# Attention scores in 64-row tiles over two PSUM banks, with one shared bank for the transposed probabilities

## The chip, the cores and the metric

The kernel runs on one core of a Trainium2 chip. The metric is the time of one execution on the device in microseconds (us). An execution is profiled once; its own time and its span (first to last instruction) stand below beside the median of the unprofiled runs. All engine times are from that one profiled execution.

## The reference, cut to what matters

```python
# x: (8, 128, 128): 8 batches of 128 tokens with 128 channels, all float32
c  = cond(x, itok_B_0_2)                  # 3 shared + 2 picked MLPs 128->512->128 per batch, mixed by a gate
# attention 1: 16 heads of 64, no mask
q, k, v = c @ Wq, c @ Wk, c @ Wv          # (8, 128, 16, 64) each
scores  = einsum('bqhd,bkhd->bhqk', q, k) * 64 ** -0.5
x = x + einsum('bhqk,bkhd->bqhd', softmax(scores), v).reshape(8, 128, 1024) @ Wo + bo
a = cond2(x, itok_B_0_8)                  # adapter 128->32->128 and layernorm per batch
# attention 2: layernorm, 16 heads of 8, causal, then layernorm and a mixture of
# 8 experts 128->256->128 with the two best by a router (exact gelu), all on a
x = x + ffn(a)
```

## The kernel before

The program is written by hand for the five engines, each with its own instruction list and semaphores. It has one loop over 14 **steps**; step s works on several batches at once: it projects batch s+1 (queries, keys, values of attention 1), scores batch s (attention 1), transposes and applies the probabilities of batch s-1, runs the adapter and the projections of attention 2 on batch s-2, scores batch s-4 and finishes batch s-5 of attention 2, and closes batch s-6 (router). Each step has four **slots** g, one for each group of four heads, and a tail. Attention 1 is thus scored in steps 0 to 7, in 32 groups; the expert layers (`moe_in`, `moe_out`) fill steps 7 to 13 and the end. Before step 0 the first half of the conditional MLPs runs, and its last jobs lie in steps 0 and 1.

In a slot TensorE does, in this order: `transpose_probs(0, ..)` (four 128x128 transposes of attention 1's probabilities), `score1`, `project` (a half of queries or keys), `values1` of the slot before, `transpose_probs(1, ..)` (attention 2), `score2`, `values2`. ScalarE does `evac_probs(0)`, `exponentials(0)`, `evac_q` (slots 0 and 1), `evac_probs(1)`, then `exponentials(1)`. VectorE takes the row maxima (`rowmax`), turns over the row sums, and evacuates keys (`evac_k`, in slots 2 and 3) and outputs. GpSimd multiplies the probabilities by the inverse sums.

Before, `score1` scores two heads by one product over all 128 rows of the array: a pair of heads lies on partitions 0 to 63 and 64 to 127 of `q1`, and `k1` holds the same pair's keys in block-diagonal form, [128, 8, 2, 128] with zeros in the off-diagonal halves, written by `evac_k` as two copies of 64 partitions each. GpSimd writes the zeros once. The result is 128x512 (four heads) in one bank, `b_score[0]` = bank 2. A float32 product is two TensorE instructions; so a group is two products of 256 columns, four instructions. `score1` of a group waits until the exponentials of the group before have been read out of that bank (`free_scores`).

The eight PSUM banks: 0 projections, 1 adapter, 2 and 3 scores, 4 and 5 transposed probabilities (of attention 1 and of attention 2), 6 and 7 outputs. Attention 2 is scored in bank 3, from its batch 4 on in banks 2 and 3 in turn. The second half of the MLPs has its hidden parts in banks 3 and 5, its shared results in bank 7, its picked results in bank 1. The expert layers' hidden parts alternate between bank 4 and bank 2 (later bank 6).

Of the kernel before, what the change touches and what calls it, by code (L numbers as in the profile page):

```python
# [20 lines left out]
P = 128  # L21
# [9 lines left out]
def build_program(nc, x, itype, ilang, exp_wi, exp_wo, sh_wi, sh_wo, gate_vecs, gate_w1, gate_w2,  # L31
# [15 lines left out]
    with ExitStack() as ctx:  # L47
# [6 lines left out]
        bank = [ctx.enter_context(nc.psum_tensor(f"bank{i}", [P, 512], F32)) for i in range(8)]  # L54
# [63 lines left out]
        k1 = [sb(f"k1_{i}", [P, NCH, 2, P]) for i in range(2)]  # L118
# [101 lines left out]
        b_proj, b_adapt, b_score, b_probT, b_out1, b_out2 = bank[0], bank[1], bank[2:4], bank[4:6], bank[6], bank[7]  # L220
# [21 lines left out]
        def hidden_bank(n):  # L242
            return bank[n % 4] if n < group_uses else (b_score[1], b_probT[1])[n % 2]
# [4 lines left out]
        def picked_bank(b):  # L248
            return bank[6] if b < GB else b_adapt

        gate_bank = (b_score[0], b_out2)
# [10 lines left out]
        both_from = GB * NG  # L262

        def score2_bank(m):
            return b_score[1 if m < both_from else m % 2]
# [10 lines left out]
        def hidden_moe(n):  # L276
            return (b_probT[0], b_score[0] if n < 4 else b_out1)[n % 2]
# [98 lines left out]
        def _(pool):  # L376
# [21 lines left out]
            for s in range(2):  # L398
                g.memset(k1[s][:, :, :, :], 0.0).then_inc(pad_done, 1)
# [59 lines left out]
        def _(pe):  # L459
# [16 lines left out]
            def up(k):  # L476
# [12 lines left out]
                for j in range(uses[k]):  # L489
                    n = first_use[k] + j  # L490
                    if n == group_uses:
                        pe.wait_ge(relu_sem(n - 1), n // 2)
                    elif n == group_uses + 1:
                        pe.wait_ge(shared_out, NS - 1)
                    elif n >= 4:
                        pe.wait_ge(relu_sem(n), (n - (4 if n < group_uses else 2)) // 2 + 1)
# [11 lines left out]
            def down(k):  # L508
                job = jobs[k]
                if job[0] == "shared":  # L510
# [11 lines left out]
                else:  # L522
# [69 lines left out]
            def score1(b, g):  # L592
# [3 lines left out]
                for c in range(2):  # L596
                    ch = 2 * g + c
                    last = mm(b_score[0][:, c * 256:(c + 1) * 256], q1[b % 2][:, ch, :],  # L598
                              k1[b % 2][:, ch, :, :], start=True, stop=True)
                last.then_inc(scores[0], 1)  # L600

            def transpose_probs(t, b, g):
                m = b * NG + g
                pe.wait_ge(norm_done[t], m + 1)
                if m:
                    pe.wait_ge(pT_done[t], m)
                if t == 0 and m == (B - 1) * NG:
                    pe.wait_ge(gelu_done, 3)
                for h in range(HG):
                    last = nc.tensor.transpose(b_probT[t][:, h * P:(h + 1) * P],  # L610
# [106 lines left out]
            def moe_in(n):  # L717
                g, e = divmod(n, NE)
                if n == 0:
                    pe.wait_ge(ld_moe, 32)  # L720
                    pe.wait_ge(pT_done[0], (B - 1) * NG)
                elif n == 1:
# [14 lines left out]
            def moe_out(k):  # L737
                e = k % NE
                if k == 0:
                    pe.wait_ge(qv_evac, 4 * B)  # L740
# [93 lines left out]
        def _(act):  # L834
# [51 lines left out]
            def exponentials(t, b, g):  # L886
# [4 lines left out]
                for h in range(HG):  # L891
                    head = g * HG + h
                    shown = (score2_bank(m) if t else b_score[0])[:, h * P:(h + 1) * P]
# [4 lines left out]
            def evac_probs(t, b, g):  # L898
# [4 lines left out]
                a_(probT[t][m % 2][:, :, :], b_probT[t][:, :], ACT.Copy).then_inc(pT_done[t], 1)  # L903
# [34 lines left out]
            for step in range(n_steps):  # L938
# [3 lines left out]
                for g in range(NG):  # L942
# [36 lines left out]
        def _(dve):  # L979
# [108 lines left out]
            def rowmax(t, b, g):  # L1088
                m = NG * b + g
                dve.wait_ge(scores[t], m + 1)  # L1090
                shown = score2_bank(m) if t else b_score[0]
                v.tensor_reduce(negmax[t][b % 2][:, g * HG:(g + 1) * HG],  # L1092
                                shown[:, :].rearrange("p (h k) -> p h k", h=HG), AX.X, ALU.max,
                                negate=True).then_inc(negmax_done[t], 1)
# [6 lines left out]
            def evac_k(b, half):  # L1101
                dve.wait_ge(pad_done, 2)
# [213 lines left out]
```

## Time and profile before

| | |
|---|---|
| median of 3 runs | 363.2 us (363.13 to 365.61) |
| profiled execution | 365.81 us |
| its span | 363.9 us |
| TensorE busy | 331.1 us, 91% |
| VectorE busy | 202.9 us, 56% |
| ScalarE busy | 197.8 us, 54% |
| GpSimd busy | 116.5 us, 32% |
| mean granted TensorE clock | 0.995 |

Busy time is the union of an engine's instructions. TensorE's instructions are pipelined and their ends are modelled: each one's duration holds the pipe's latency, so neighbours overlap, and starts are to be compared rather than durations added. "PEld" is the weight load, which runs beside the products.

### The profile page before, as it was taken

What the parts mean: (1) busy time and instruction counts of PE and PEld (TensorE: products, weight loads), DVE (VectorE), ACT (ScalarE), POOL (GpSimd) and SP (SyncE); (2) the same over time, 40 slices, a digit from 0 to 9 for tenths busy, and PEclk for the clock granted to TensorE, in tenths of its full rate; (3) what the DMA queues carried; (4) which work ended last, traced back from release to release, by engine and by line L of the source; (5) the groups of instructions that cost most, each with busy time, mean ns of one, the idle gap of its engine ahead of it and who ended that gap; (6) DMA issues with size and microseconds to landing.
All of it is one profiled execution on the core that took longest, in us unless ns stands there. A gap on an engine that the chain in (4) does not pass through costs nothing.

```text
span 363.9 us, 7285 instructions
## 1 busy us (share of the span) xinstructions
PE 331.1 (91%) x2380; PEld 255.7 (70%) x2396; DVE 202.9 (56%) x606; ACT 197.8 (54%) x697; POOL 116.5 (32%) x171
## 2 busy tenths in 40 slices
PE   8999899999999789798898999979998799989885
PEld 6457857566897667576686876658786677777775
DVE  1812153525153865759559477686755884653642
ACT  2131023254554626467497576895848588956241
POOL 2140200012212234445645546664334533320100
PEclk9999999999999999999999999999999999989999
DMA  4996740510024013213041130411304050000000
GB/s 132 302 345 183 220 128 9 157 48 0 2 51 181 0 28 85 52 51 68 17 111 28 44 70 22 103 33 46 67 2 109 2 115 11 3 14 0 18 0 16
DMA packets 47657, 26.12 MB, mean 72 GB/s; under 512 B 22788, under 2 KB 44164, under 8 KB 47492
## 3 DMA queue, kind: packets, MB, share of 16 engines
q1 hardware_dynamic: 47188, 25.58, 25.9%
q8 instruction: 20, 0.33, 0.4%
q14 instruction: 17, 0.14, 0.1%
q10 hardware_dynamic: 432, 0.08, 0.1%
HBM read 21.97 MB, written 3.67 MB: 70 GB/s over the span
## 4 chain that ended last, share of the span: by engine, by line
PE 65%; DVE 16%; ACT 11%; issue 6%; POOL 0%; DVEq 0%; ACTq 0%; POOLq 0%
PE bank L598 7%; PE bank L733 6%; PE bank L582 6%; PE bank L520 6%; PE bank L498 6%; PE bank L751 5%; PE bank L610 4%; PE bank L634 4%; PE bank L532 4%; PE bank L502 4%; PE bank L585 3%; DVE negmax L1092 3%; ACT prob L894 3%; DVE k L1108 2%; DVE sT L1171 2%
## 5 line engine op out<-in xcount | busy, mean ns | idle before, releaser
L1092 DVE TENSOR_REDUCE negmax<-bank 128x4 f32<-128x512 f32 x64 | 44.1, 689 | 37.8 <-PE bank L598 24.2
L413 POOL TENSOR_TENSOR prob<-prob,rinv 128x512 f32<-128x512 f32 x32 | 33.3, 1041 | 93.3 <-DVE rinv L1098 93.2
L894 ACT ACTIVATE prob<-bank,negmax 128x128 f32<-128x128 f32 x128 | 45.0, 364 | 25.5 <-DVE negmax L1092 25.5
L903 ACT ACTIVATE probT<-bank 128x512 f32<-128x512 f32 x64 | 37.9, 599 | 3.4 <-PE bank L610 3.3
L751 PE MATMUL bank<-hid_all,xTw 128*128 128x128 f32 x256 | 35.3, 282 | 2.0 <-ACT xTw L922 1.1
L598 PE MATMUL bank<-k,q 128*128 128x256 f32 x128 | 34.1, 388 | 2.9 <-ACT prob L894 2.8
L751 PEld LDWEIGHTS bank<-hid_all,xTw 128*128 128x128 f32 x256 | 31.7, 191 | 6.1 <-issue 3.7
L922 ACT ACTIVATE xTw<-bank 128x512 f32<-128x512 f32 x32 | 18.9, 597 | 29.2 <-PE bank L733 25.7
L733 PE MATMUL bank<-sT,hid_all 128*128 128x256 f32 x128 | 33.9, 400 | 0.3 <-ACT xTw L922 0.3
L1005 DVE TENSOR_SCALAR hid_all<-bank 128x512 f32<-128x512 f32 x20 | 13.7, 691 | 32.0 <-PE bank L498 17.6
L1171 DVE SCALAR_TENSOR_TENSOR sT<-bank,wtok,sT 128x128 f32<-128x128 f32 x64 | 19.4, 344 | 15.8 <-PE bank L751 15.7
L598 PEld LDWEIGHTS bank<-k,q 128*128 128x128 f32 x128 | 22.0, 190 | 8.2 <-ACT prob L894 5.0
L733 PEld LDWEIGHTS bank<-sT,hid_all 128*128 128x128 f32 x128 | 23.3, 198 | 4.3 <-ACT xTw L922 1.5
L894 ACT ACTIVATE ew<-bank,negmax 128x128 f32<-128x128 f32 x64 | 22.5, 368 | 6.8 <-DVE negmax L1092 6.8
L413 POOL TENSOR_TENSOR ew<-ew,rinv 128x512 f32<-128x512 f32 x16 | 16.7, 1044 | 29.6 <-DVE rinv L1098 29.6
L894 ACT ACTIVATION_READ_ACCUMULATOR prob<-bank,negmax 128x1 f32 x128 | 25.9, 203 | 0.0
L894 ACT ACTIVATE sw<-bank,negmax 128x128 f32<-128x128 f32 x64 | 22.7, 375 | 5.4 <-DVE negmax L1092 5.3
L625 PE MATMUL bank<-probT,v 128*64 128x128 f32 x256 | 20.4, 284 | 3.9 <-DVE oT L1116 3.9
L916 ACT ACTIVATE v<-bank 128x512 f32<-128x512 f32 x16 | 9.6, 598 | 26.4 <-PE bank L585 26.4
L413 POOL TENSOR_TENSOR sw<-sw,rinv 128x512 f32<-128x512 f32 x16 | 16.7, 1044 | 22.4 <-DVE rinv L1098 22.3
L1108 DVE COPY k<-bank 64x512 f32<-64x512 f32 x32 | 21.9, 684 | 2.6 <-PE bank L582 1.4
L498 PE MATMUL bank<-xT,sw 128*128 128x512 f32 x48 | 22.7, 608 | 0.7 <-ACT hid_all L847 0.7
(153 smaller groups left out, 664.9 us busy)
## 6 DMA issues: line engine op xcount, KB each, us to landing
ew<-in_L_cond_expert_wi SPq DMA_DIRECT2D x8, 512.0 KB, 4.0
ew<-in_L_cond_expert_wo SPq DMA_DIRECT2D x8, 512.0 KB, 5.3
k_dram<-pieces SPq DMA_DIRECT2D x24, 96.0 KB, 1.8
ew<-q_dram SPq DMA_DIRECT2D x24, 96.0 KB
ew<-k_dram SPq DMA_DIRECT2D x24, 96.0 KB
hid_all<-in_L_ffn_w SPq DMA_DIRECT2D x1, 1024.0 KB, 4.9
sw<-in_L_cond_share_wi SPq DMA_DIRECT2D x3, 256.0 KB, 4.6
sw<-in_L_cond_share_wo SPq DMA_DIRECT2D x3, 256.0 KB, 5.4
```

The costliest lines, as they stand in the source:

```text
L413: g.tensor_tensor(part, part, rinv[t][b % 2][:, heads].unsqueeze(2).broadcast_to([P, HG, P]), ALU.mult).then_inc(norm_done[t], 1)
L498: last = mm(hidden_bank(n)[:, :], swi[:, i, j * P:(j + 1) * P], xT[:, grp * GB:(grp + 1) * GB, :], start=True, stop=True)
L520: last = mm(shared_bank(si)[:, :], swo[:, i, c, :], hid[n % 8][:, :], start=(c == 0), stop=(c == FC - 1))
L582: last = mm(b_proj[:, c * P:(c + 1) * P], w[:, ch * P:(ch + 1) * P], cT[:, b, :], start=True, stop=True)
L598: last = mm(b_score[0][:, c * 256:(c + 1) * 256], q1[b % 2][:, ch, :], k1[b % 2][:, ch, :, :], start=True, stop=True)
L733: last = mm(hidden_moe(n)[:, c * GM * P:(c + 1) * GM * P], mw1[:, (e * MC + c) * P:(e * MC + c + 1) * P], zT[:, g * GM:(g + 1) * GM, :], s ...
L751: last = mm(moe_bank(k)[:, bb * P:(bb + 1) * P], hM[k % 4][:, (c * GM + bb) * P:(c * GM + bb + 1) * P], mw2[:, e * MC + c, :], start=(c == ...
L894: last = a_(prob[t][b % 2][:, head, :], shown, ACT.Exp, bias=negmax[t][b % 2][:, head:head + 1], accum_out=rowsum[t][b % 2][:, head:head + 1])
L903: a_(probT[t][m % 2][:, :, :], b_probT[t][:, :], ACT.Copy).then_inc(pT_done[t], 1)
L1092: v.tensor_reduce(negmax[t][b % 2][:, g * HG:(g + 1) * HG], shown[:, :].rearrange("p (h k) -> p h k", h=HG), AX.X, ALU.max, negate=True).t ...
L1108: last = v.tensor_copy(k1[b % 2][rows, 4 * half:4 * half + 4, odd, :], b_proj[rows, :].rearrange("p (c k) -> p c k", c=4))
L1171: last = v.scalar_tensor_tensor(acc[:, b, :], moe_bank(k)[:, bb * P:(bb + 1) * P], wtok[:, b, e:e + 1], acc[:, b, :], op0=ALU.mult, op1=AL ...
```

## The change

Attention 1 is scored head by head: one product over 64 rows and 128 columns of keys for each head, even heads on partitions 0 to 63 into bank 2, odd heads on partitions 64 to 127 into bank 3. A group is four products, eight instructions. `k1` loses its zeros and the second half of its columns; `evac_k` is one copy of 128 partitions, and the zeroing is gone. `rowmax` and the exponentials read from the two banks. Attention 2 is scored in bank 4, later in banks 3 and 4. Both attentions' probabilities are transposed into bank 5, by turns and each after the other's evacuation, as long as batches are projected; batch 6 of attention 1 uses bank 0 and batch 7 bank 2. ScalarE evacuates attention 2's transposed probabilities ahead of the queries. The second half of the MLPs has its hidden parts in banks 4 and 1 and both kinds of results in bank 7, with waits between them.

```diff
-        bank = [ctx.enter_context(nc.psum_tensor(f"bank{i}", [P, 512], F32)) for i in range(8)]
+        low = [ctx.enter_context(nc.psum_tensor(f"bank{i}", [P, 512], F32)) for i in range(2)]
+        pair = ctx.enter_context(nc.psum_tensor("pair", [P, 2, 512], F32))
+        high = [ctx.enter_context(nc.psum_tensor(f"bank{i}", [P, 512], F32)) for i in range(4, 8)]
+        bank = [low[0], low[1], pair[:, 0, :], pair[:, 1, :], *high]
...
-        k1 = [sb(f"k1_{i}", [P, NCH, 2, P]) for i in range(2)]
+        k1 = [sb(f"k1_{i}", [P, NCH, P]) for i in range(2)]
...
-        b_proj, b_adapt, b_score, b_probT, b_out1, b_out2 = bank[0], bank[1], bank[2:4], bank[4:6], bank[6], bank[7]
+        b_proj, b_adapt, b_score2, b_probT, b_out1, b_out2 = bank[0], bank[1], bank[3:5], bank[5], bank[6], bank[7]
+        half_score = pair[:, :, 0:2 * P]
...
         def hidden_bank(n):
-            return bank[n % 4] if n < group_uses else (b_score[1], b_probT[1])[n % 2]
+            return bank[n % 4] if n < group_uses else (b_score2[1], b_adapt)[n % 2]
...
         def picked_bank(b):
-            return bank[6] if b < GB else b_adapt
+            return bank[6] if b < GB else b_out2
...
+        lag = 4
+        shared_until, proj_until = (B - 2) * NG, (B - 1) * NG
+        def probT_bank(t, m):
+            if t or m < shared_until:
+                return b_probT
+            return b_proj if m < proj_until else bank[2]
...
         def hidden_moe(n):
-            return (b_probT[0], b_score[0] if n < 4 else b_out1)[n % 2]
+            return (bank[2], b_score2[0] if n < 4 else b_out1)[n % 2]
...
-            for s in range(2):
-                g.memset(k1[s][:, :, :, :], 0.0).then_inc(pad_done, 1)
...
(down of a shared job)
+                    if si > NS:
+                        pe.wait_ge(expert_out, GB + si - NS)
(down of a picked job)
+                    if b >= GB:
+                        pe.wait_ge(shared_out, min(NS + 1 + b - GB, 2 * NS))
...
(score1)
                 for c in range(2):
                     ch = 2 * g + c
-                    last = mm(b_score[0][:, c * 256:(c + 1) * 256], q1[b % 2][:, ch, :],
-                              k1[b % 2][:, ch, :, :], start=True, stop=True)
+                    for odd in range(2):
+                        rows = slice(odd * DH1, (odd + 1) * DH1)
+                        last = mm(pair[:, odd, c * P:(c + 1) * P], q1[b % 2][rows, ch, :],
+                                  k1[b % 2][rows, ch, :], start=True, stop=True)
...
             def transpose_probs(t, b, g):
                 m = b * NG + g
                 pe.wait_ge(norm_done[t], m + 1)
+                if t:
+                    pe.wait_ge(pT_done[0], min(m + lag * NG + 1, shared_until))
+                elif m == shared_until:
+                    pe.wait_ge(qv_evac, 4 * B)
+                elif m == proj_until:
+                    pe.wait_ge(gelu_done, 3)
+                elif lag * NG < m < shared_until:
+                    pe.wait_ge(pT_done[1], m - lag * NG)
                 if m:
                     pe.wait_ge(pT_done[t], m)
-                if t == 0 and m == (B - 1) * NG:
-                    pe.wait_ge(gelu_done, 3)
...
(ScalarE's slot)
+                    if c2 is not None:
+                        evac_probs(1, c2, g)
                     if pn is not None and g < 2:
                         evac_q(pn, g)
-                    if c2 is not None:
-                        evac_probs(1, c2, g)
...
(rowmax, attention 1)
+                    v.tensor_reduce(largest.rearrange("p (c o) -> p o c", o=2),
+                                    half_score.rearrange("p o (c k) -> p o c k", c=2), AX.X, ALU.max,
+                                    negate=True).then_inc(negmax_done[t], 1)
...
(evac_k)
-                for odd in range(2):
-                    rows = slice(odd * DH1, (odd + 1) * DH1)
-                    last = v.tensor_copy(k1[b % 2][rows, 4 * half:4 * half + 4, odd, :],
-                                         b_proj[rows, :].rearrange("p (c k) -> p c k", c=4))
-                last.then_inc(k_evac, 1)
+                v.tensor_copy(k1[b % 2][:, 4 * half:4 * half + 4, :],
+                              b_proj[:, :].rearrange("p (c k) -> p c k", c=4)).then_inc(k_evac, 1)
```

## Rows read from the trace of the kernel before

**Rows 1.** The page: busy times, granted clock in 40 slices, the chain's shares by engine.
```profile
PE 331.1 (91%) x2380; PEld 255.7 (70%) x2396; DVE 202.9 (56%) x606; ACT 197.8 (54%) x697; POOL 116.5 (32%) x171
...
PEclk9999999999999999999999999999999999989999
...
PE 65%; DVE 16%; ACT 11%; issue 6%; POOL 0%; DVEq 0%; ACTq 0%; POOLq 0%
```

**Rows 2.** Windows (length, then PE, PEld, DVE, ACT, POOL busy): steps 3, 5, after 7.
```profile
136.80:157.00 20.20, 17.75 (x130) 13.97 (x129) 12.84 (x35) 10.31 (x42) 8.12 (x13) 1.00 0.25 62
...
179.60:203.50 23.90, 22.71 (x199) 18.04 (x200) 15.42 (x41) 17.79 (x78) 12.45 (x17) 1.00 0.21 53
...
248.00:364.00 116.00, 102.13 (x816) 83.74 (x823) 68.13 (x252) 71.18 (x202) 32.73 (x49) 0.99 0.14 31
```

**Rows 3.** Groups by shape: busy us, mean ns of one | idle before, releaser.
```profile
L598 PE MATMUL bank<-k,q 128*128 128x256 f32 x128 | 34.1, 388 | 2.9 <-ACT prob L894 2.8
...
L894 ACT ACTIVATE ew<-bank,negmax 128x128 f32<-128x128 f32 x64 | 22.5, 368 | 6.8 <-DVE negmax L1092 6.8
...
L1108 DVE COPY k<-bank 64x512 f32<-64x512 f32 x32 | 21.9, 684 | 2.6 <-PE bank L582 1.4 <-issue 1.0
...
L625 PE MATMUL bank<-probT,v 128*64 128x128 f32 x256 | 20.4, 284 | 3.9 <-DVE oT L1116 3.9
...
L1116 DVE COPY oT<-bank 128x512 f32<-128x512 f32 x16 | 10.7, 670 | 0.2
...
L690 PEld LDWEIGHTS bank<-probT,v 128*32 128x32 f32 x256 | 5.2, 107 | 7.1 <-issue 4.6
```

**Rows 4.** Chain that ended last, step 3: start us, us, what.
```profile
136.93 0.88 PE bank L598 x4
...
140.12 1.13 PE bank L598 x4
141.25 0.89 PE bank L582 x8
142.14 0.59 PE bank L625 x8
...
143.14 0.59 PE bank L610 x4
...
156.74 0.44 PE bank L610 x4
```

**Rows 5.** Timeline of step 5, TensorE: products and weight loads.
```profile
183.29 1.03 PE L598 MATMUL bank<-k,q 128*128 128x256 f32 x4
...
183.94 1.08 PEld L582 LDWEIGHTS bank<-cT,wq_s 128*128 128x128 f32 x8
...
184.16 1.05 PE L582 MATMUL bank<-cT,wq_s 128*128 128x128 f32 x8
...
186.76 0.29 PEld L652 LDWEIGHTS bank<-aw,hA 32*128 32x128 f32 x2
...
187.17 0.16 PEld L690 LDWEIGHTS bank<-probT,v 128*32 128x32 f32 x8
```

**Rows 6.** The same chain: key copies, first and last of 14.
```profile
108.65 0.68 DVE k L1108
...
214.58 0.69 DVE k L1108
```

**Rows 7.** The same chain: score groups, first and last of 26.
```profile
71.46 0.86 PE bank L598 x4
...
230.79 1.13 PE bank L598 x4
```

**Rows 8.** Timeline of step 5, slot 1: transposes and what ScalarE evacuates.
```profile
182.80 0.66 PE L610 MATMUL bank<-ident,prob 128*128 128x128 f32 x4
182.80 0.61 ACT L909 ACTIVATE q<-bank 128x512 f32<-128x512 f32 x1
...
183.28 0.62 ACT L903 ACTIVATE probT<-bank 128x512 f32<-128x512 f32 x1
```

More of the change, by code:

```diff
@@ L248, in picked_bank @@
         def picked_bank(b):
-            return bank[6] if b < GB else b_adapt
-        gate_bank = (b_score[0], b_out2)
+            return bank[6] if b < GB else b_out2
+        gate_bank = (bank[2], b_out2)
         up_in_projection = {0: 9, 2: 10}
@@ L262, in build_program @@
         both_from = GB * NG
+        lag = 4
[4 more added lines that the diff above has]
+            return b_proj if m < proj_until else bank[2]
         def score2_bank(m):
-            return b_score[1 if m < both_from else m % 2]
+            return b_score2[1 if m < both_from else m % 2]
         def moe_bank(k):
@@ L491, in up @@
                     if n == group_uses:
-                        pe.wait_ge(relu_sem(n - 1), n // 2)
+                        pe.wait_ge(shared_out, NS)
                     elif n == group_uses + 1:
-                        pe.wait_ge(shared_out, NS - 1)
+                        pe.wait_ge(relu_sem(n - 4), (n - 4) // 2 + 1)
                     elif n >= 4:
@@ L604, in transpose_probs @@
                 pe.wait_ge(norm_done[t], m + 1)
+                if t:
[6 more added lines that the diff above has]
+                    pe.wait_ge(pT_done[1], m - lag * NG)
                 if m:
                     pe.wait_ge(pT_done[t], m)
-                if t == 0 and m == (B - 1) * NG:
-                    pe.wait_ge(gelu_done, 3)
                 for h in range(HG):
-                    last = nc.tensor.transpose(b_probT[t][:, h * P:(h + 1) * P],
+                    last = nc.tensor.transpose(probT_bank(t, m)[:, h * P:(h + 1) * P],
                                                prob[t][b % 2][:, g * HG + h, :], ident[:, :])
@@ L720, in moe_in @@
                     pe.wait_ge(ld_moe, 32)
-                    pe.wait_ge(pT_done[0], (B - 1) * NG)
-                elif n == 1:
                     pe.wait_ge(exp_done[0], B * NG)
@@ L739, in moe_out @@
                 if k == 0:
-                    pe.wait_ge(qv_evac, 4 * B)
+                    pe.wait_ge(pT_done[0], proj_until)
                 elif k <= NE:
@@ L892, in exponentials @@
                     head = g * HG + h
-                    shown = (score2_bank(m) if t else b_score[0])[:, h * P:(h + 1) * P]
+                    shown = score2_bank(m)[:, h * P:(h + 1) * P] if t else pair[:, h % 2, (h // 2) * P:(h // 2 + 1) * P]
                     last = a_(prob[t][b % 2][:, head, :], shown, ACT.Exp,
@@ L902, in evac_probs @@
                     act.wait_ge(pv_done[t], m - 1)
-                a_(probT[t][m % 2][:, :, :], b_probT[t][:, :], ACT.Copy).then_inc(pT_done[t], 1)
+                a_(probT[t][m % 2][:, :, :], probT_bank(t, m)[:, :], ACT.Copy).then_inc(pT_done[t], 1)
             def evac_q(b, half):
@@ L1090, in rowmax @@
                 dve.wait_ge(scores[t], m + 1)
[L1091 to L1094, printed above, removed]
+                largest = negmax[t][b % 2][:, g * HG:(g + 1) * HG]
+                if t == 0:
+                    v.tensor_reduce(largest.rearrange("p (c o) -> p o c", o=2),
+                                    half_score.rearrange("p o (c k) -> p o c k", c=2), AX.X, ALU.max,
+                                    negate=True).then_inc(negmax_done[t], 1)
+                else:
+                    v.tensor_reduce(largest, score2_bank(m)[:, :].rearrange("p (h k) -> p h k", h=HG), AX.X, ALU.max,
+                                    negate=True).then_inc(negmax_done[t], 1)
             def inverse(t, b, g):
@@ L1101, in evac_k @@
             def evac_k(b, half):
-                dve.wait_ge(pad_done, 2)
                 dve.wait_ge(proj_done, 6 * b + 3 + half)
@@ L1269, in _ @@
                         dve.wait_ge(pv_done[1], NG * (a - 3))
-                    dve.wait_ge(pad_done, 6)
+                    dve.wait_ge(pad_done, 4)
                     v.tensor_copy(v2_heads(v2[a % 4]),
```

## The prediction, made before the changed kernel ran

> **What bounds the kernel now.** I read the page's totals first: TensorE is busy 91% of the span, VectorE and ScalarE about 55%, and the chain that ended last runs 65% on TensorE, 16% on VectorE, 11% on ScalarE [rows 1]. The granted clock is at its upper level (2.4 GHz, 0.9 or more) in all slices but one, so it takes no part. Then the windows by step: in step 5 TensorE is busy for 22.7 of 23.9 us, in step 3 for 17.8 of 20.2 us, so the earlier steps have gaps that something else ends; everything after step 7 (116 us) is outside the change, which can only shift it [rows 2]. Then the chain inside the steps, piece by piece, because it tells which of the score groups and key copies decide. Two kinds of stretches alternate in it: TensorE's list played off without a gap, and a loop "score, row maximum, exponentials, next score", or a run of VectorE work from the key copies to the outputs. So neither an engine's sum nor its share answers the question; I count the pieces of the chain that the change touches.
>
> **1. The score products.** Before, a group is four instructions of 256 columns. From its start to the next product it takes 184.16 - 183.29 = 0.87 us [rows 5], 213 ns each; the chain shows 0.86 to 0.88 for it [rows 4, 7]. Where it had to wait for the exponentials, its weight load and the pipe's latency are laid bare: 1.13 us [rows 4]. After, there are eight instructions of 128 columns. With the full array such an instruction takes 107 ns (eight in 0.89 us in the chain, `project` [rows 4]); so the whole gain hangs on even and odd heads running side by side. The trace of before has no pair of row tiles. The nearest rows are the column tiles of `values1`: eight instructions of 128 columns, two heads at a time, are 0.59 us in the chain [rows 4], and the group has 20.4 / 256 = 80 ns for each instruction against 34.1 / 128 = 266 ns for one of the old score instructions [rows 3]. That is pairwise overlap. It carries a price: the transposes behind such a tiled group take 0.59 us, behind an untiled one 0.44 [rows 4]. So leaving a tiling costs 0.15 us (the next weight load doesn't run ahead), and entering it is inside the 0.59. The new products load 128 columns of weights where `values1` loads 64; the first load is exposed, so I add 0.05 us: half of the 0.11 to 0.13 that loads of 128 columns are apart (eight in 1.08 us, two in 0.29: (1.08 - 0.29) / 6 = 0.13 [rows 5]; 0.89 / 8 = 0.11 by the products).
>
> A new group is then 0.59 + 0.05 + 0.15 = 0.79 us where TensorE's list decides, against 0.87: -0.08. Where the row maximum follows in the chain, the 0.15 behind it doesn't count: 0.64 against 0.88, -0.24. Where it waited for the exponentials: `values1`'s eight span 0.66 from first start to modelled end, +0.05 and +0.15 = 0.86 against 1.13: -0.27. The chain holds 26 of the 32 groups in steps 0 to 7 (first and last in [rows 7]): 16 of the first kind, 5 each of the others. Sum: 1.3 + 1.2 + 1.4 = **-3.9 us**. Bounds: without the overlap of the loads the group is rival 1, +0.30 on a list-bound one; as cheap as `values1` with its neighbours' switches hidden, 0.59 against 0.87, it is -0.28.
>
> Here a rule stands against the trace. Loads of different column tiles overlap in the rows: the eight loads of `values2` (32 columns, 107 ns each) lie within 0.16 us, so they start (160 - 107) / 7 = 8 ns apart, where a quarter of the full loads' pace would be 27 ns or more [rows 3, 5]. The Trainium skill's page "TensorE: Matmul & The Clock Gate", Part 3, says that a weight load overlaps running products only when the row group differs; these tiles differ in columns alone, so the trace allows more than the rule, and row tiles, which the rule does allow, ought to overlap at least as well. By the rule and by the rows alike the sum would stay as it is.
>
> **2. The key copies.** `evac_k` goes from two copies of 64 partitions (684 ns each) to one of 128; the nearest row is `evac_o`'s copy of the same 128x512 from PSUM, 670 ns [rows 3]. VectorE saves 16 x 0.7 = 11 us of work. On the chain are 14 copies, in steps 1 to 6: 2, 2, 2, 4, 2, 2 (first and last in [rows 6]); each pair gives back one, 7 x 0.69 = **-4.8 us**. What is late next: in step 1 the copy stands between the key projection and `project(.., 4)`, and all of 0.69 is gained; in steps 4 to 6 the copies lie in one long VectorE stretch that ends at row maxima, for which TensorE's scores come almost as late. I take back 1.0 us for such second paths. Bounds: nothing taken back, or 2.5 us (half).
>
> **3. One transpose bank (steps 5 and 6).** Only there are both attentions transposed while projections run. A new wait stands in front of `transpose_probs(0, ..)` of slots 1 to 3: until ScalarE has evacuated attention 2's of the slot before. Behind it in TensorE's list are `score1`, the projection and the values; who waits for these is ScalarE with the next exponentials, which has attention 2's exponentials to do meanwhile. In slot 1 of step 5 the transposes start at 182.80 and the evacuation lies at 183.28 to 183.90, after `evac_q` [rows 8]. With the two in the new order the evacuation begins at about 182.5 (`evac_q` leaves 182.80 free, and the exponentials ahead of it end earlier by the score's gain) and ends at 183.1: the transposes start at 183.15, 0.35 us later. In slot 2 they come 0.27 later, in slot 3 about 0.1, as there ScalarE and not TensorE was waited for; VectorE's stretch from the key copies on begins 0.1 to 0.2 late. Cost 0.35 us a step: **+0.7 us**. The other wait (attention 2's transposes for attention 1's evacuation, some 2 us earlier in ScalarE's order) is hidden by `score1` and the projection. `evac_q` behind `evac_probs(1)` ends about 0.6 us later, and the projection that needs its bank is a slot away in slot 0; in slot 1 as well. Bounds: 0, and rival 2.
>
> **4. Edits at nothing.** GpSimd's memsets are gone; they lay ahead of the steps, and GpSimd has 0% of the chain [rows 1]. The second half's MLP results share bank 7: each `down` waits for the evacuation of the one before, with at least a projection (0.89 us [rows 4]) between them, against a copy of 0.6 (like those in [rows 8]); if that cover were gone it would be 0.6 us in each of five. The row maximum over two banks reads as many elements; the exponentials read as before. Waits after step 7 only change banks. 0.3 us of loss for all of it as a bound, none taken. Likewise for the first-use waits of banks 4 and 1, whose producers ended in the first half.
>
> **The sum.** -3.9 - 4.8 + 1.0 + 0.7 = -7.0 us. About 0.6 us of the score gain is lost again in steps 5 and 6, where the new wait takes it: **-6.4 us**. The profiled execution is 365.8 us (span 363.9 and 1.9 around it), 2.6 above the median of 363.2; it becomes 359.4, and the median **356.8 us**, -1.8%. Own range 354 to 360.
>
> **The rivals.**
> *Rival 1, slower: row tiles overlap their products but not their weight loads.* A load's pace goes with the columns: two loads of only 32 rows, but 128 columns, take 0.29 us; less the 0.11 between them that is 0.18 for one, and eight full ones in 1.08 leave no more than that [rows 5]. If loads for the two row halves queue up, a group takes 8 x 107 = 0.86 us, and entering and leaving the tiling come on top, 0.15 each: 1.17 against 0.87, +0.30 on 16 groups, +0.16 on 5, +0.13 on 5: +6.2 us. With the keys' -4.8, +1.0, +0.7 and about 1.5 for groups that get onto the chain, +4.6: 368 us. It decides as soon as a group is longer than about 1.05 us between its neighbours. Against it: the loads of `values2` overlap. The Trainium skill's page "TensorE: Matmul & The Clock Gate", section LDWEIGHTS, has the same rule (time by columns, not by contraction rows), which the 32-row loads bear out; whether two halves overlap no run here shows yet.
> *Rival 2, no change: the shared bank makes one loop of both attentions.* In the six slots 1 to 3 of steps 5 and 6 an evacuation (0.6 us) and a group of transposes (0.59 us [rows 4]) come in series: 6 x 1.2 = +7.2 us in place of 0.7. -6.4 + 6.5 = 0: 363 us. For it: step 5 has TensorE busy for 95% [rows 2]. Against it: attention 2's exponentials (4 x 0.37 us [rows 3]) lie behind the evacuation and cover the transposes.
> *Rival 3, all of it: nothing comes late behind the copies, and the switches are hidden in waits.* -3.9 - 4.8 with a further 1.5: 353 us.
>
> **How the numbers follow.** Forecast 0.50, rival 1 0.17, rival 2 0.15, rival 3 0.13, others 0.05. The range 353 to 367 leaves out half of rival 1 and the ends. A measurement of this kernel tells about 1% (3.6 us) from no change. Faster by over 1% (below 359.6): most of the forecast and rival 3, 0.59. Within 1%: rival 2, the edge of the forecast, a third of rival 1, 0.28. Slower: 0.13.
>
> **What would show it.** Step 1: eight score instructions with pairs starting together and 0.6 to 0.7 us from first start to modelled end (rival 1: over 1.0); transposes or projections behind them 0.15 later than before; steps 0 and 1, which have few VectorE pieces, hardly shorter but for one copy. Step 2: 16 key copies of about 0.67 us, steps 1 to 4 shorter by 0.7 to 2 us each. Step 3: in steps 5 and 6 transposes that wait for ScalarE for some tenths of a us; rival 2 shows over 1 us each and steps 5 and 6 longer than 24 us. After step 7 the same 116 us. I am wrong above all if row tiles don't run like column tiles, or if the VectorE stretches have a TensorE or ScalarE path closer behind them than I read.

## The result, and the profile after

The changed kernel takes 358.75 us (median of 5 runs, 358.16 to 360.43) against 364.13 us before (median of 5): a ratio of 0.9863, 95% interval 0.9824 to 0.9903, so 1.4% or 5.4 us faster. 356.8 us was forecast, 6.4 us below a median before of 363.2. The profiled execution is one of 358.75 us with a span of 356.3 us; before it was 365.81 and 363.9.

The page's totals, clock and chain by engine, to be laid beside [rows 1]:

```profile
PE 326.5 (92%) x2508; PEld 247.7 (70%) x2524; DVE 191.3 (54%) x590; ACT 198.6 (56%) x697; POOL 112.8 (32%) x169
...
PEclk9999999999999999999999999999999899999999
...
PE 65%; DVE 15%; ACT 9%; issue 8%; DMA 2%; SPq 1%; DVEq 0%; ACTq 0%
```

VectorE has lost 11.6 us of work, TensorE only 4.6 us, and the chain still lies on TensorE for 65%. The 2% of DMA is the chain's new start (transfers that the first matrices wait for, before step 0), not a new transfer in the steps.

The groups by shape that answer to [rows 3]:

```profile
L617 PE MATMUL pair<-k,q 64*128 64x128 f32 x256 | 22.9, 297 | 3.4 <-ACT prob L917 3.2
...
L1132 DVE COPY k<-bank 128x512 f32<-128x512 f32 x16 | 10.9, 684 | 3.0 <-PE bank L599 2.9
L1139 DVE COPY oT<-bank 128x512 f32<-128x512 f32 x16 | 10.7, 666 | 0.0
```

256 score instructions are busy for 22.9 us, 89 ns each, where full-array instructions of 128 columns in `project` follow one another every 111 (0.89 us for eight [rows 4]): they do overlap. Each of the 16 key copies of 128 partitions lasts as long (684 ns) as each of the 32 copies of 64 did, so half of that work is gone. One group of scores in step 6 (timeline, TensorE) shows how:

```profile
201.30 0.52 PEld L617 LDWEIGHTS pair<-k,q 64*128 64x128 f32 x8 [0.17 <-issue]
201.30 0.72 PE L617 MATMUL pair<-k,q 64*128 64x128 f32 x8
...
201.95 0.97 PEld L599 LDWEIGHTS bank<-cT,wq_s 128*128 128x128 f32 x8
201.95 1.16 PE L599 MATMUL bank<-cT,wq_s 128*128 128x128 f32 x8
```

Eight loads of 128 columns lie within 0.52 us, where eight full ones need 0.97 to 1.08 [rows 5]: loads for the two row halves run side by side too, and rival 1 is refuted. But the projection behind them starts with its load, at the same 201.95 as its first product, and not 0.22 us ahead as before [rows 5]. The chain (start, us, what) gives the prices. In step 4 this group is list-bound, that is, TensorE waits for nobody and only the length of its own list counts:

```profile
155.71 0.65 PE pair L617 x8
156.35 1.09 PE bank L599 x8
```

0.65 + 1.09 = 1.74 us against 0.86 to 0.88 + 0.89 = 1.76 before [rows 4, 7]. A list-bound group gains 0.02 us and not 0.08: leaving the tiling costs a projection 0.20 (1.09 - 0.89), more than the 0.15 that transposes pay.

Where the time went is best seen by steps. A step is counted here from the start of its first score group to the next step's; the last column is from the start of step 7 to the start of `output1` of step 8. All are from profiled executions, in us.

| kernel | 0 | 1 | 2 | 3 | 4 | 5 | 6 | 7 to 8 |
|---|---|---|---|---|---|---|---|---|
| before | 21.83 | 21.99 | 21.64 | 20.25 | 22.61 | 23.85 | 23.96 | 40.47 |
| changed | 21.49 | 21.46 | 20.24 | 18.17 | 20.83 | 23.86 | 24.81 | 40.00 |
| gain | 0.34 | 0.53 | 1.40 | 2.08 | 1.78 | -0.01 | -0.85 | 0.47 |

Steps 2 to 4 give 5.3 us, steps 5 and 6 give back 0.9: these are the steps in which the transposes share a bank. The columns add up to 5.7 us, with 0.2 ahead of step 0 to 5.9. The two profiled spans differ by 7.6 us; the rest, 1.7 us, lies behind the start of step 8's `output1` (96.0 us to the end before, 94.3 after) and comes from the granted clock, as the last section shows. In the other direction, 0.4 to 0.5 us of the gain is lost outside the span: the runs of the changed kernel are 2.4 to 2.5 us longer than their spans, those of before 1.9 to 2.1.

The timeline shows the waits of TensorE, as idle time in brackets, and two of the evacuations by ScalarE that end them:

```profile
200.04 0.61 ACT L926 ACTIVATE probT<-bank 128x512 f32<-128x512 f32 x1
...
200.75 0.63 PE L635 MATMUL bank<-ident,prob 128*128 128x128 f32 x4 [0.50 <-issue]
...
213.05 0.63 PE L635 MATMUL bank<-ident,sw 128*128 128x128 f32 x4 [0.32 <-issue]
...
220.73 0.60 ACT L939 ACTIVATE v<-bank 128x512 f32<-128x512 f32 x1 [3.61 <-PE bank L602]
...
221.42 0.63 PE L635 MATMUL bank<-ident,prob 128*128 128x128 f32 x4 [0.51 <-issue]
```

The first wait is in slot 1 of step 6, attention 1's transposes waiting for attention 2's evacuation (200.04 to 200.65; the wait priced in step 3 of the prediction). Slots 2 and 3 have none in front of attention 1's transposes. The second is attention 2's transposes in slot 3, waiting for attention 1's evacuation, which the prediction called hidden. The third opens step 7: bank 0 is used for the first time, and ScalarE must first evacuate the last projection out of it (220.73 to 221.33); the prediction names no such wait. All three are marked "issue" and not with a releaser; who is waited for has to be read off the code.

### The profile page after: what moved, and what is told of

It reads as the page before. It is cut to its first block, busy times and chain, and to the rows that moved or that the text cites. A ratio compares the mean times of both kernels' runs of the same rounds, so it can differ in the third digit from the quotient of the medians.

```text
span 356.3 us, 7520 instructions
## 1 busy us (share of the span) xinstructions
PE 326.5 (92%) x2508; PEld 247.7 (70%) x2524; DVE 191.3 (54%) x590; ACT 198.6 (56%) x697; POOL 112.8 (32%) x169
## 4 chain that ended last, share of the span: by engine, by line
PE 65%; DVE 15%; ACT 9%; issue 8%; DMA 2%; SPq 1%; DVEq 0%; ACTq 0%
PE bank L599 7%; PE bank L535 6%; PE bank L635 5%; PE bank L774 5%; PE bank L659 4%; PE pair L617 4%; PE bank L549 4%; PE bank L511 4%; PE pair L756 3%; PE bank L515 3%; PE bank L602 3%; PE bank L756 3%; PE bank L650 2%; DVE eT L1147 2%; ACT sw L917 2%
## 5 line engine op out<-in xcount | busy, mean ns | idle before, releaser
L917 ACT ACTIVATE prob<-pair,negmax 128x128 f32<-128x128 f32 x128 | 45.0, 365 | 20.9 <-DVE negmax L1116 20.9
L1116 DVE TENSOR_REDUCE negmax<-pair 128x4 f32<-128x512 f32 x32 | 22.0, 688 | 22.3 <-PE pair L617 22.2
L917 ACT ACTIVATION_READ_ACCUMULATOR prob<-pair,negmax 128x1 f32 x128 | 26.1, 204 | 0.0
L617 PE MATMUL pair<-k,q 64*128 64x128 f32 x256 | 22.9, 297 | 3.4 <-ACT prob L917 3.2
L1120 DVE TENSOR_REDUCE negmax<-bank 128x4 f32<-128x512 f32 x24 | 16.5, 689 | 16.0 <-PE bank L703 15.9
L617 PEld LDWEIGHTS pair<-k,q 64*128 64x128 f32 x256 | 16.8, 186 | 11.0 <-ACT prob L917 5.8
L535 PE MATMUL bank<-hid_all,sw 128*128 128x512 f32 x48 | 21.6, 592 | 0.0
L756 PE MATMUL pair<-sT,hid_all 128*128 128x256 f32 x72 | 18.9, 390 | 0.3 <-ACT xTw L945 0.3
L635 PE MATMUL bank<-ident,prob 128*128 128x128 f32 x112 | 17.7, 281 | 1.5 <-issue 1.5
L602 PE MATMUL bank<-wv_s,cT 128*128 128x512 f32 x32 | 17.1, 615 | 2.1 <-ACT v L939 1.6
```

What stands on the lines that cost most here:

```text
L535: last = mm(shared_bank(si)[:, :], swo[:, i, c, :], hid[n % 8][:, :], start=(c == 0), stop=(c == FC - 1))
L602: last = mm(b_proj[:, :], cT[:, b, :], wv_s[:, half * 512:(half + 1) * 512], start=True, stop=True)
L617: last = mm(pair[:, odd, c * P:(c + 1) * P], q1[b % 2][rows, ch, :], k1[b % 2][rows, ch, :], start=True, stop=True)
L635: last = nc.tensor.transpose(probT_bank(t, m)[:, h * P:(h + 1) * P], prob[t][b % 2][:, g * HG + h, :], ident[:, :])
L756: last = mm(hidden_moe(n)[:, c * GM * P:(c + 1) * GM * P], mw1[:, (e * MC + c) * P:(e * MC + c + 1) * P], zT[:, g * GM:(g + 1) * GM, :], s ...
L917: last = a_(prob[t][b % 2][:, head, :], shown, ACT.Exp, bias=negmax[t][b % 2][:, head:head + 1], accum_out=rowsum[t][b % 2][:, head:head + 1])
```

## The experiments

Each was measured in 5 rounds beside the kernel before. Medians of before were 364.31 (the first four), 363.83 (the next four) and 364.48 us (the last three).

| kernel | median us | ratio to before | 95% interval | shortest run us (its granted clock) |
|---|---|---|---|---|
| banks | 367.04 | 1.0087 | 1.0057 to 1.0117 | 366.27 (1.000) |
| one_copy | 359.25 | 0.9872 | 0.9838 to 0.9905 | 357.70 (1.000) |
| two_copies | 363.97 | 1.0011 | 0.9988 to 1.0033 | 363.82 (0.999) |
| full_rows | 362.03 | 0.9940 | 0.9913 to 0.9967 | 360.80 (1.000) |
| edge | 357.96 | 0.9855 | 0.9818 to 0.9891 | 357.10 (0.999) |
| order | 365.02 | 1.0027 | 0.9999 to 1.0055 | 363.35 (0.995) |
| order_part | 360.48 | 0.9901 | 0.9865 to 0.9938 | 358.53 (1.000) |
| early | 358.88 | 0.9869 | 0.9839 to 0.9899 | 357.27 (1.000) |
| q_first | 359.40 | 0.9862 | 0.9820 to 0.9903 | 358.88 (0.994) |
| edge_early | 358.25 | 0.9819 | 0.9778 to 0.9861 | 356.75 (0.999) |
| best | 356.56 | 0.9775 | 0.9734 to 0.9815 | 355.96 (0.999) |

The last column belongs beside the median: it shows each kernel with its clock at the upper level nearly throughout (order has no such run). The shortest of before is 363.01 (0.999). The changed kernel has no such run either, its shortest is 358.16 at 0.995; taking the one clock stretch out of its profiled execution (1.06 us, last section) leaves 357.7, an estimate.

And their steps, counted as above (without order and edge_early, whose profiled executions hold half-clock stretches in steps 2 to 4 and in step 2; step 2 of full_rows and of q_first holds one too):

| kernel | 0 | 1 | 2 | 3 | 4 | 5 | 6 |
|---|---|---|---|---|---|---|---|
| banks | 21.83 | 21.99 | 21.64 | 20.24 | 22.61 | 25.11 | 25.92 |
| one_copy | 21.74 | 21.74 | 20.46 | 18.87 | 21.34 | 23.19 | 23.31 |
| two_copies | 21.51 | 21.84 | 21.34 | 19.63 | 22.18 | 24.80 | 25.61 |
| full_rows | 21.75 | 21.74 | 21.47 | 18.87 | 21.35 | 24.25 | 25.06 |
| edge | 21.49 | 21.46 | 20.26 | 18.16 | 20.83 | 23.86 | 24.13 |
| order_part | 21.49 | 21.26 | 20.23 | 18.16 | 20.84 | 24.43 | 25.25 |
| early | 21.49 | 21.45 | 20.24 | 18.16 | 20.83 | 23.60 | 24.46 |
| q_first | 21.49 | 21.46 | 20.49 | 18.17 | 20.83 | 24.34 | 25.30 |
| best | 21.49 | 21.07 | 20.23 | 18.15 | 20.76 | 23.44 | 23.60 |

**banks: the sharing by itself.**

```diff
 (changed kernel)
-                    for odd in range(2):
-                        ... 64-row products into pair[:, odd, ...]
+                    last = mm(pair[:, 0, c * 256:(c + 1) * 256], q1[b % 2][:, ch, :],
+                              k1[b % 2][:, ch, :, :], start=True, stop=True)
 (evac_k, k1 with zeros and rowmax as before)
```

> The changed bank plan and its waits, with the products and key copies of before (all 128 rows, keys with zeros, two copies). It is the cost of the sharing by itself. The prediction's step 3 says +0.7 us against before. What the trace of the changed kernel shows (about 0.5 us of waiting in slot 1 of steps 5 and 6, and 0.5 us at the start of step 7, where bank 0 is waited for) says +1.5 to +2.5 us. Rival 2 says +7.

+2.7 us between the medians, +3.2 us by the ratio, +3.3 between the shortest runs. Steps 0 to 4 are those of before to 0.01 us, so the other bank moves in them (the second half of the MLPs in banks 4, 1 and 7) cost nothing. Step 5 is 1.26 us longer, step 6 1.96. TensorE's waits in the profile, those of step 5 and the one at the start of step 7:

```profile
183.37 0.63 PE L635 MATMUL bank<-ident,prob 128*128 128x128 f32 x4 [0.64 <-issue]
...
196.58 0.63 PE L635 MATMUL bank<-ident,ew 128*128 128x128 f32 x4 [0.75 <-issue]
...
230.05 0.63 PE L635 MATMUL bank<-ident,prob 128*128 128x128 f32 x4 [0.51 <-issue]
```

0.64 + 0.75 in step 5, the same again in step 6 (0.64 and 0.76), 0.51 at the start of step 7: 3.3 us. The sum closes. The prediction's +0.7 is refuted, and rival 2's +7.2 as well: only one of the three slots that it counts waits in front of attention 1's transposes.

**one_copy: the key copies by themselves.**

```diff
 (kernel before)
-        k1 = [sb(f"k1_{i}", [P, NCH, 2, P]) for i in range(2)]
+        k1 = [sb(f"k1_{i}", [P, NCH, P]) for i in range(2)]
-                              k1[b % 2][:, ch, :, :], start=True, stop=True)
+                              k1[b % 2][:, ch:ch + 1, :].broadcast_to([P, 2, P]), start=True, stop=True)
 (evac_k as one copy of 128 partitions)
```

The kernel leaves out the separation of the two heads: its scores are those of two heads summed.

> Before, with one key copy of 128 partitions for each half in place of two; each product reads these keys twice, so the scores are those of two heads summed: part of the computation is changed, the instructions otherwise stay as before. The key copies by themselves: the prediction says -3.8 us (-4.8 on the chain, 1.0 taken back). If the 14 copies on the chain have close second paths, -2 or less. The steps 1 to 4 should be 0.7 to 1 us shorter each, steps 5 and 6 too, as no transpose waits for a bank here.

-5.1 us (ratio: -4.7). By steps: 0.09, 0.25, 1.18, 1.38, 1.27, 0.66, 0.65, together 5.5 us. Steps 2 and 3 gain more than the one copy each that the chain's count gave them (two pieces of one half, 0.7 us); probably the copies of slot 2, not on that chain, held up what came after too, but no run separates them. Step 1 gains less than its 0.69: there a second path lay close behind. Its chain now goes through slot 3's scores, row maximum and exponentials to an output:

```profile
106.80 0.88 PE bank L598 x4
...
107.70 0.70 DVE negmax L1092
...
108.43 1.21 ACT prob L894 x7
...
110.06 0.67 DVE oT L1113
```

This part alone gives nearly all that the whole change gives.

**two_copies: the changed kernel without that part.**

```diff
-                v.tensor_copy(k1[b % 2][:, 4 * half:4 * half + 4, :],
-                              b_proj[:, :].rearrange("p (c k) -> p c k", c=4)).then_inc(k_evac, 1)
+                for odd in range(2):
+                    rows = slice(odd * DH1, (odd + 1) * DH1)
+                    last = v.tensor_copy(k1[b % 2][rows, 4 * half:4 * half + 4, :],
+                                         b_proj[rows, :].rearrange("p (c k) -> p c k", c=4))
+                last.then_inc(k_evac, 1)
```

> The changed kernel with the key copy again as two copies of 64 partitions, products in 64-row tiles. If copies decide as the prediction says, it is 3 to 4.5 us slower than the changed kernel, 361.5 to 363. If the tiles and not the copies brought the gain, within 1.5 us of the changed kernel.

363.97 us, 5.2 above the changed kernel, no faster than before. It confirms one_copy from the other end, and lies 1 us above the range that was expected. By steps the difference is 6.05 us (0.02, 0.38, 1.10, 1.46, 1.35, 0.94, 0.80): beside the tiles and the shared bank the single copy is worth 0.5 us more than alone. Tiles and sharing cancel: without the copies the change is worth nothing.

**full_rows: the changed kernel without the tiles.** The edit is that of banks with the dense keys of one_copy.

```diff
-                    for odd in range(2):
-                        ... 64-row products into pair[:, odd, ...]
+                    last = mm(pair[:, 0, c * 256:(c + 1) * 256], q1[b % 2][:, ch, :],
+                              k1[b % 2][:, ch:ch + 1, :].broadcast_to([P, 2, P]), start=True, stop=True)
```

> The changed kernel with products over all 128 rows and 256 columns into bank 2 (the dense keys read twice, so the scores are those of two heads summed: part of the computation is changed), one key copy, the new bank plan. It takes away the 64-row tiles alone. By the prediction (-3.9 us for the tiles) it is 3 to 4 us slower than the changed kernel, 362 to 363. By the trace of the changed kernel, where a tiled group and the projection behind it take 0.65 + 0.21 us, no less than the 0.87 of before, only the loops of steps 2, 3 and 7 gain, some 0.3 us ten times, partly behind something else: 1.5 to 2.5 us slower, 360.2 to 361.3.

362.03 us; the tiles are worth 3.3 us between the medians, 2.8 by the two ratios. By steps they give 0.26, 0.28, 0.2, 0.70, 0.52, 0.39, 0.25 (for step 2 one_copy's 20.46 stands in, as 3 us of half clock lie in that step of the profiled execution and steps 0 to 4 are alike otherwise) and 0.45 in step 7: 3.1 us. The tiles are thus worth less than the prediction's 3.9 and more than the 1.5 to 2.5 that the list-bound group's 0.02 us suggested. What gains in steps 2 to 4 are the loop-bound groups, those whose scores somebody waits for: where the row maximum follows, a group is 0.67 us where it was 0.88 [rows 4]; behind a wait it is 0.71 + 0.20 for 1.13 [rows 4]. The row maximum itself takes as long over two banks as over one (688 ns and 689):

```profile
134.38 0.67 PE pair L617 x8
...
135.08 0.70 DVE negmax L1116
...
137.36 0.71 PE pair L617 x8
138.07 1.09 PE bank L599 x8
```

(the changed kernel's chain, step 3).

**edge: no wait for bank 0.**

```diff
-        shared_until, proj_until = (B - 2) * NG, (B - 1) * NG
+        shared_until, proj_until = (B - 2) * NG + 1, (B - 1) * NG
```

> The changed kernel, but the first transposes of step 7 (batch 6, slot 0) still use the shared bank 5 and don't wait for the last projection to be evacuated out of bank 0. If the 0.5 us wait at the start of step 7 is on the path, steps 6 to 7 are 0.5 us shorter and the kernel 0.5 us faster (358.2), which a measurement hardly tells; the start of step 7 in the profile does. If it only covers another wait, nothing.

Step 6 is 24.13 us for 24.81, 0.68 less, the wait is gone from the profile, all other steps are equal to 0.02. The gain is a little more than the 0.5 us expected. The medians differ by 0.8 us, which the intervals don't separate; the step does.

**early: the evacuation that slot 3 waits for.**

```diff
-                    if c1 is not None:
+                    ahead = step in (5, 6)
+                    if c1 is not None and not (ahead and g == 3):
                         evac_probs(0, c1, g)
...
+                    if ahead and g == 2:
+                        evac_probs(0, c1, 3)
                     if n2 is not None:
                         exponentials(1, n2, g)
```

> The changed kernel; in steps 5 and 6 ScalarE evacuates attention 1's transposed probabilities of slot 3 ahead of attention 2's exponentials of slot 2, for which it waits anyway. It removes the 0.2 to 0.3 us that attention 2's transposes of slot 3 wait for the shared bank. If that wait is on the path: steps 5 and 6 shorter by 0.2 to 0.3 us each, 358.2; if exponentials get late by it, up to 0.6 slower each.

Steps 5 and 6 are 0.26 and 0.35 shorter, the size of the wait in each (0.22 and 0.32). The median doesn't show it (358.88, where 358.2 was expected); the shortest run (357.27) does by some 0.4 us against the changed kernel's estimated 357.7.

**q_first: ScalarE's old order.**

```diff
+                    if pn is not None and g < 2:
+                        evac_q(pn, g)
                     if c2 is not None:
                         evac_probs(1, c2, g)
-                    if pn is not None and g < 2:
-                        evac_q(pn, g)
```

> The changed kernel with ScalarE's old order: the queries are evacuated ahead of attention 2's transposed probabilities. The shared bank comes free 0.6 us later in slots 0 and 1 of steps 5 and 6. If the wait in front of attention 1's transposes is on the path (0.5 us in slot 1 today), steps 5 and 6 are 0.6 to 1.2 us longer each: 360 to 361. If ScalarE's exponentials cover it, as the prediction argued for most of it, under 0.5 us in all.

Steps 5 and 6 are 0.48 and 0.49 longer, just under the expected 0.6 each; the median, 359.40 us, is below the 360 to 361 expected. The change's new order is worth 1 us in the steps. The wait in slot 1 grows from 0.50 to 0.99 us, and the steps with it, so the wait for the shared bank lies on the path: it is not covered by the exponentials.

**order and order_part: one change of tiling less.** A change of tiling is a switch of TensorE between the full array, 64-row tiles and 64-column tiles.

```diff
-                    if pn is not None:
-                        project(pn, g)
                     if c1 is not None and g:
                         values1(c1, g - 1)
+                    if pn is not None:
+                        project(pn, g)
```

> The changed kernel with values1 ahead of project in TensorE's list in all slots, so that the 64-row tiles are followed by 64-column tiles and then by the full array: three changes of tiling for a slot in place of four. If a change of tiling costs about 0.2 us, list-bound steps 1, 5 and 6 gain 0.2 in each of slots 1 to 3, 0.6 us a step; in steps 2 to 4, where the key copy behind the projection starts a long VectorE stretch, the projection 0.59 us later costs up to 0.6 a step. Sum near 0. If a change between the two tilings costs as much as two, steps 1, 5 and 6 stay as they are.

> The same, in steps 1, 5 and 6 alone, where TensorE's list decides. By the price of a change of tiling (0.2 us), 9 slots x 0.2 = 1.8 us faster than the changed kernel, 357; if two tilings next to each other cost as much as leaving both, 358.75.

In order_part's chain of step 1 a slot reads:

```profile
101.43 0.65 PE pair L617 x8
102.08 0.59 PE bank L650 x8
102.66 1.09 PE bank L599 x8
103.75 1.79 PE bank L549 x16
```

and in the changed kernel's

```profile
101.38 0.65 PE pair L617 x8
102.03 1.09 PE bank L599 x8
103.11 0.59 PE bank L650 x8
103.70 1.98 PE bank L549 x16
```

4.12 against 4.31 us: one change less is 0.19. From 64-row tiles to 64-column tiles costs no more than entering the latter from the full array. But step 1 as a whole gains only 0.20, as in slot 3 the last key copy now stands bare before `project(.., 4)`:

```profile
107.21 1.10 PE bank L599 x8
108.31 0.02 issue
108.33 0.70 DVE k L1135
```

and steps 5 and 6 lose 0.57 and 0.44, because there the key copy of slot 2 comes 0.59 us later and the VectorE stretch behind it is late again. The expected 1.8 us faster is refuted: 360.48, 1.7 slower between the medians, 0.8 by the steps. The price of a change of tiling is not refuted. For order, in all steps, 365.02 us where about no change was expected. Its profiled execution has three stretches at half clock within steps 2 to 4, so its steps don't say what is lost there; its shortest run, 363.35 at 0.995, is 4.8 us above order_part's 358.53 at 1.000, and the two kernels differ in steps 2 to 4 alone. With the price of one half-clock stretch taken off (1.1 to 2.7 us, last section) some 2 to 4 us are left for the later projection, an estimate, where 1.8 was the most expected. None of order's 12 runs has a mean clock above 0.995; whether the new order brings such stretches about stays open.

**edge_early and best.** edge_early is both edits together; best adds `values1` ahead of `project` in slots 1 and 2 of step 1 and slot 1 of steps 4, 5 and 6.

```diff
+                    late = (step, g) in ((1, 1), (1, 2), (4, 1), (5, 1), (6, 1))
-                    if pn is not None:
+                    if pn is not None and not late:
                         project(pn, g)
                     if c1 is not None and g:
                         values1(c1, g - 1)
+                    if pn is not None and late:
+                        project(pn, g)
```

> Both edits to the sharing that shortened steps: the first transposes of step 7 in bank 5, and the early evacuation in slot 3 of steps 5 and 6. Alone they took 0.68 us off step 6, and 0.26 and 0.35 off steps 5 and 6; together 1.3 us: 357.5, if nothing else comes late.

> The same two edits, and values1 ahead of project in five slots in which no key copy depends on it closely: slots 1 and 2 of step 1, slot 1 of steps 4, 5 and 6. One change of tiling less in each, 0.2 us: 1.0 us more where TensorE's list decides, 356.5. If the projection 0.59 us later is waited for, as it was in steps 5 and 6 of the full reordering, nothing or slower.

edge_early: 358.25 us, ratio 0.9819; steps 5 and 6 are 23.60 and 23.76, 1.3 us less than in the changed kernel, as added up; the median shows 0.5 of it, the ratios 0.4%, that is 1.6 us. best: 356.56 us as expected, steps 1, 5 and 6 at 21.07, 23.44 and 23.60: 0.39, 0.42 and 1.21 us less. Of the 1.0 us expected from the five slots the steps show 0.8 (0.39 in step 1, 0.07 in step 4, 0.16 each in 5 and 6). Its ratio of 0.9775 (0.9734 to 0.9815) lies below the changed kernel's interval: 2.2% faster than before, the fastest version here.

## Why the prediction was right, and where its steps were not

The forecast of 356.8 us is 1.9 us under the measured 358.75, inside its own range, because a term that was much too small and two that missed by about 1 us in different ways nearly cancelled. Part of the distance is in neither: the forecast starts from a median before of 363.2 us (3 runs), and before is 364.13 in the result (5 runs). The sum itself is 1.0 us off, and that it is so little is luck.

| term | predicted | by itself |
|---|---|---|
| key copies | -3.8 | -5.1 (one_copy), -5.2 (two_copies against changed); -5.5 and -6.1 by steps |
| score tiles | -3.9 | -3.3 (full_rows against changed), -3.1 by steps |
| bank sharing | +0.7, and 0.6 more | +2.7 to +3.2 (banks) |
| sum | -6.4 | -5.4 measured on the whole |

**Step 1, the tiles: mechanism right, sizes off.** Pairs run side by side and their loads too; of the two prices the entry was right (0.65 against 0.64 predicted), the exit wrong: 0.20 and not 0.15 when a projection follows. I took it from transposes behind `values1` and applied it to all. With it the list-bound gain (1.3 us predicted) all but vanishes; the loop-bound kinds held (0.21 and 0.22 against 0.24 and 0.27).

**Step 2, the copies: the right price (684 ns, half the number), the wrong discount.** The 1.0 us taken back for second paths was put in the wrong place and was too much on the whole. It was meant for steps 4 to 6, which gained 1.27, 0.66 and 0.65 of the 1.38, 0.69 and 0.69 counted; the second path lay in step 1, where "all of 0.69 is gained" came as 0.25. And the count of pieces on the chain was no upper bound: 5.1 to 5.5 us against the 4.8 counted. A chain goes through one of several that are close. The worst single reading is to count nothing for the copies off the chain in steps 2 and 3, which gained 0.5 and 0.7 us more than counted.

**Step 3, the shared bank: the step that failed.** It priced one wait in front of attention 1's transposes at 0.35 us a step in slot 1 and saw smaller ones in slots 2 and 3, where none came. The runs show three waits: in slot 1 (0.50 in the changed kernel, 0.64 in banks), in slot 3 in front of attention 2's transposes (0.22 to 0.32, 0.75 in banks), which I called hidden "some 2 us earlier in ScalarE's order", though in slot 3 that evacuation stands behind ScalarE's exponentials of slot 2, and early, which puts it ahead of them, takes the wait away; and at step 7, where the first use of bank 0 waits for its evacuation (0.51). That wait stands in the diff (`qv_evac, 4 * B`); the prediction's step 4 has it among "Waits after step 7 only change banks". edge, early and q_first each move one of them, and the steps follow by 0.68, 0.61 and 0.97 us.

**Step 4, edits at nothing: right inside the span, not outside it.** banks has steps 0 to 4 as before to 0.01 us. But the prediction took "1.9 around" the span as fixed. In the kernels that keep the zeroing of `k1` (before, banks, one_copy) a run is 1.9 to 2.1 us longer than its span, in all that leave it out 2.3 to 2.5. full_rows has the bank plan of banks, the dense keys and full-array products of one_copy and no zeroing, and is at 2.3 to 2.5: so the loss of about 0.4 us goes with the zeroing. Why stays open.

**The rivals.** Rival 1 (loads queue up) is refuted by the eight loads in 0.52 us. Rival 2 (one loop of both attentions) has its place right and its size wrong: 3.2 and not 7.2 us. Rival 3 erred the other way. Of what should show: pairs and 0.6 to 0.7 us for a group came (0.71); "0.15 later" was 0.20; 16 copies of 0.67 came as 0.68; steps 2 to 4 were shorter by 1.4 to 2.1 us, but step 1 by only 0.53. "After step 7 the same 116 us" came as 114.3: the 1.7 us are the different price of one half-clock stretch in each profiled execution (last section), not the change's doing.

## What to carry to other kernels

Before giving a product a smaller tile, lay its neighbours in the list beside it: here the overlap of two row halves brought a group from 0.87 to 0.65 us, and leaving the tiling (0.20 us) took nearly all of it back wherever TensorE's list decided; only loops that wait for the product's end gained. A plan that needs more PSUM banks is paid for where banks get shared, and each wait that it adds, a first-use wait at a phase's border too, is to be followed to what its releaser does just before. And look for copies split by partition: here a copy of 512 columns took 684 ns for 64 partitions and for 128, and making one of two was worth more than all the rest.

## What the runs showed of the hardware that I had not expected

**Loads for the two row halves overlap, and behind such tiles the next load isn't ahead of its product.** Eight loads of 64 rows by 128 columns lie in 0.52 us, eight full ones in 0.97 to 1.08. The Trainium skill's page "TensorEngine Tiling (Array Packing)", Key Properties, says that a change of the tiling mode drains the engine; order_part against the changed kernel puts 0.19 us on one such change; that a drain is what takes this time no run here shows.

**The granted clock falls to half for some 3 us, in different places in different executions.** In the changed kernel's timeline the same eight products, 3 us apart:

```profile
278.06 1.16 PE L774 MATMUL bank<-hid_all,xTw 128*128 128x128 f32 x8 [0.43 <-DVE sT L1194]
...
281.27 2.07 PE L774 MATMUL bank<-hid_all,xTw 128*128 128x128 f32 x8 [0.16 <-DVE sT L1194]
```

and windows over that stretch and over one of the kernel before (length, busy times, granted clock third from the right):

```profile
281.20:284.60 3.40, 3.33 (x17) 3.33 (x17) 1.28 (x7) 0.94 (x1) 1.04 (x1) 0.54 0.00 0
```
```profile
320.40:323.60 3.20, 3.20 (x10) 2.75 (x11) 0.96 (x5) 0.60 (x1) 0.00 (x0) 0.50 0.13 41
```

0.50 is 1.2 GHz, the lower level. Ahead of it TensorE had stood still several times for 0.4 to 0.7 us, waiting for VectorE or ScalarE, with short bursts between. The price can be read from two `output2` starts: they are 19.53 us apart around that stretch (266.27 to 285.80), and 18.47 in edge, which has none there: 1.06 us. It depends on the place: before's one stretch makes its span 363.9 us, where its runs with a mean clock of 1.0 have 361.0 to 361.3, some 2.7 us. The profiled execution of best had three such stretches, and with 359.92 us is the slowest of its six; those of banks, two_copies and early had none.

The mean granted clock of each run accounts for most of the spread within a kernel. The runs of before at 0.999 or 1.0 all take 363.0 to 363.4 us, those at 0.994 to 0.995 take 364.1 to 365.8, those at 0.991 take 366.2 to 367.3, and the one at 0.986 takes 367.9. One stretch lowers the mean by about 0.005. So a median depends on how many stretches its few runs happened to meet, and changes of half a us were judged here by their steps. Whether a kernel without the gaps ahead of these stretches would be spared them was not tried.
